# Attention edges of a graph layer: looked-up logits by head, exponentials written into PSUM rows, a shorter final chain

## Chip, cores and metric

The kernel is one program on one core of a Trainium2 chip. The metric is the device time of that core in microseconds. Before the change it was run three times: 1822.0, 1820.07 and 1823.82 us, median 1822.0.

## What is computed

A graph network with 3125 nodes of 256 channels runs through four blocks: a graph convolution with a gate, a mixture of 4 experts whose router is a small graph attention (GAT) layer, a second graph attention with edge features, and a mixture of 8 experts. The change lies in the second block's router, which the reference writes as:

```python
h = (x_flat @ W_gat).reshape(M, HEADS, NUM_EXPERTS)
a_src = (h * att_src).sum(-1)
a_dst = (h * att_dst).sum(-1)
e = jax.nn.leaky_relu(a_src[src] + a_dst[dst], negative_slope=0.2)
ee = jnp.exp(e - e_max[dst])
denom = jax.ops.segment_sum(ee, dst, num_segments=M)
agg = jax.ops.segment_sum(h[src] * alpha[:, :, None], dst, num_segments=M).reshape(M, HEADS * NUM_EXPERTS) + b_gat
scores = _layernorm(agg, ln_gamma, ln_beta).reshape(M, HEADS, NUM_EXPERTS).mean(1)
```

with 4 heads, 4 experts, 32768 edges in no order, `alpha = ee / denom[dst]`, and a loop edge for each node. The two best scores of a node pick its experts.

## The kernel before, in words

Nodes are kept as P = 125 partitions of J = 25 nodes: node = 25 * hi + lo. `block_gat_tables` makes a table `h_table` of 20 floats (HF) a node in DRAM: 16 values of h (HX) and the 4 source logits. It also makes `c.a_dst`, the 4 destination logits, and `c.most`, the largest source logit of each head. `block_gat_edges` (from L820 on) then takes the edges in B2 = 32 steps. A step is G2 = 8 groups of 128 edges, one edge a partition. No scheduler is at work: each engine's program is written out, and semaphores order them.

- SP loads a line with the high digits of the destinations, one line a step, in two buffers (L880). After the last of them it loads the expert weights (`c.wts.load`).
- POOL issues 8 indirect gathers a step from `h_table` by source node (L893), in a ring of S2 = 4 slots. It waits for `ring_free` of four steps ago.
- PE, `look(i)` (L927): one-hot of the high digit times `a_b`, which is a_dst as three bf16 parts. It gives, for each edge, the logits of all 25 nodes of its partition: 100 numbers an edge in PSUM (`looked`).
- DVE, `find(i)`: `looked` times the one-hot of the low digit (L986, two halves of 400), then a sum over the 25 nodes (L991), which gives `a_dst_e`.
- DVE, `logits(i)`: `cap` = a_dst_e + most (L996), the wait for the gathers, `logit` = ring + a_dst_e (L998), a leaky ReLU of each (L1000, L1001), `below` = logit - cap (L1003).
- ACT: `ex` = exp(below) (L902).
- DVE, `payloads(i - 1)`: a step later, the copy of ex into `rows` (L1007), h times ex into `rows` (L1008), the one-hot of the high digit (L1011), and the payload of 500 numbers an edge, low one-hot times rows (L1014). `rows` and `hi_row` lie in the PSUM tensor `beside`.
- PE, `add_up(i)` (L935): 8 matmuls of 128x500 in fp32 that add the payload to `ps_sum`.

DVE's order in a step is written out in `step`:

```python
compare((k + 1) % 2, ...)
find(i, k % 2)
logits(i, k % 2, k % S2, ...)
payloads(i + (-1), (k - 1) % 2, (k - 1) % S2)
```

where `compare` (L980) makes the high one-hot of the next step in bf16 from SP's line. PE's order is look(i + 2), add_up(i). After the loop DVE turns the sums into scores (L1038 to L1061: loop edges added, divided by the denominators, layer norm, mean over heads), `top2_gates` picks two experts, and a barrier ends the block. On DVE, `link(...)` around an operation makes the next one wait for its completion.

Of the kernel before, what the change touches and what calls it, by code (L numbers as in the profile page):

```python
# [14 lines left out]
BF16 = mybir.dt.bfloat16  # L15
# [6 lines left out]
P = 125  # L22
J = N // P
# [791 lines left out]
def block_gat_edges(nc, c, io):  # L815


    with ExitStack() as ctx:
# [27 lines left out]
        stat = m.sb("stat", [P, 4, J])  # L846
        score = m.sb("score", [P, J, NE0])
# [5 lines left out]
        rows = beside[:, 0:2 * G2 * HF].rearrange("q (s g f) -> q s g f", s=2, f=HF)  # L853
        hi_row = beside[:, 2 * G2 * HF:2 * G2 * HF + P]
# [8 lines left out]
        with nc.Block() as block:  # L863
# [88 lines left out]
            def _(v):  # L952
# [13 lines left out]
                three_parts(v, link, [a_b[:, i, :, :] for i in range(3)], a_rest[:], c.a_dst[:])  # L966
# [16 lines left out]
                def find(i, s):  # L983
                    v.wait_ge(s_["looked_up"], i + 1)
                    for half in range(2):
                        ins = v.tensor_tensor(found[:, s, half * 4:half * 4 + 4, :, :],  # L986
                                              looked[s][:, half, 0:4 * J * HEADS].rearrange("q (g j h) -> q g j h", g=4, j=J),
                                              spread(lo_hot[:, some(i * G2 + half * 4, 4), :], 3, [Q2, 4, J, HEADS]), ALU.mult)
                    ins.then_inc(s_["looked_free"], 1)
                    v.wait_ge(s_["looked_free"], i + 3)  # L990
                    v.tensor_reduce(a_dst_e[:, s, :, :], found[:, s, :, :, :].rearrange("q g j h -> q g h j"), AX_X, ALU.add).then_inc(s_["found_done"], 1)  # L991

                def logits(i, s, slot, seen):

# [7 lines left out]
                    v.wait_ge(s_["logit_chain"], i * 4 + 4)  # L1002
                    v.tensor_tensor(below[:, s, :, :], logit[:, s, :, :], cap[:, s, :, :], ALU.subtract).then_inc(s_["exp_ready"], 1)  # L1003

                def payloads(i, s, slot):
                    v.wait_ge(s_["exp_done"], i + 1)
                    v.tensor_copy(rows[:, s, :, HX:HF], ex[:, s, :, :])  # L1007
                    v.tensor_tensor(rows[:, s, :, 0:HX].rearrange("q t (h e) -> q t h e", e=NE0), ring[:, slot, :, 0:HX].rearrange("q t (h e) -> q t h e", e=NE0),  # L1008
                                    spread(ex[:, s, :, :], 3, [Q2, G2, HEADS, NE0]), ALU.mult).then_inc(s_["ring_free"], 1)
# [6 lines left out]
                                    spread(rows[:, s, :, :], 2, [Q2, G2, J, HF]), ALU.mult).then_inc(s_["payload_ready"], 1)  # L1016
# [967 lines left out]
```

## Time and profile before

| | |
|---|---|
| median of three runs | 1822.0 us (1820.07 to 1823.82) |
| the profiled execution | 1818.5 us, its span 1816.7 us |
| busy over the span | PE 1238.9 us (68%), DVE 1270.8 us (70%), POOL 912.3 us (50%), ACT 336.4 us (19%) |
| edge loop, 257.0 to 610.35 us | PE 277.81, DVE 311.81, POOL 249.65, ACT 8.90 us busy; granted PE clock 0.90 of full |
| chain behind it, 610.35 to 626.0 us | DVE 13.93 us busy, PE 0 |

The page of the profile gives busy time for each engine over the whole span. The engines take turns at being the limit in the four blocks, so the shares say little about one stage. The windows above are the stage that the change touches. In rows of a timeline the first number is the start in us from the span's start, the second the duration; in brackets stands the idle time of the engine before it and who ended it.

### The profile page before, as it was taken

The page shows a single profiled execution, that of the slowest core. Times are in us where ns is not written, and L with a number is a line of the kernel's source. Part 1 is how long each engine was busy: PE and PEld are TensorE (multiplying, and loading weights), DVE is VectorE, ACT ScalarE, POOL GpSimd, SP SyncE. Part 2 cuts the span into 40 slices and gives each one's busy share as a digit, 9 for nine tenths or more (in the row PEclk, how much of TensorE's full clock was granted, in tenths as well). Part 3 has the DMA queues.
Part 4 walks back from the last instruction along what each step waited for, and adds up shares of the span by engine and source line. Part 5 has one row for each costly group of instructions (what it writes and reads, how often), then busy time and mean ns, then how long its engine had stood idle before and what let it go on. Part 6 is the DMA issues. An engine that isn't in the chain of part 4 may idle for free. (4 is left out here: it accounts for less than half of the span.)

```text
span 1816.7 us, 29009 instructions
## 1 busy us (share of the span) xinstructions
PE 1238.9 (68%) x8183; PEld 906.8 (50%) x8184; DVE 1270.8 (70%) x2900; ACT 336.4 (19%) x775; POOL 912.3 (50%) x914
## 2 busy tenths in 40 slices
PE   2567445888888489997163666766666646699990
PEld 0366343444444178996142333344444326699990
DVE  5966847999999667775825888866666675544444
ACT  1202200000000024443130111111111102244440
POOL 2000037777776046664027777777777720355540
PEclk9655557999999789999585898877777765799995
DMA  5043031121214024444649744344343327122227
GB/s 133 3 161 119 1 103 37 31 37 31 36 31 123 12 77 135 134 137 136 180 149 345 182 108 108 106 107 108 106 107 107 106 63 256 38 73 69 72 64 220
DMA packets 81807, 188.49 MB, mean 104 GB/s; under 512 B 20770, under 2 KB 38824, under 8 KB 81056
## 3 DMA queue, kind: packets, MB, share of 16 engines
q0 software_dynamic: 38960, 86.81, 18.5%
q1 hardware_dynamic: 42756, 100.68, 17.9%
q8 instruction: 30, 0.49, 0.1%
q14 instruction: 61, 0.50, 0.1%
HBM read 156.44 MB, written 31.39 MB: 103 GB/s over the span
## 5 line engine op out<-in xcount | busy, mean ns | idle before, releaser
L1664 POOL DMA_INDIRECT windows_ring<-z_table,tables_src_i x415 | 399.2, 962 | 175.6 <-issue 123.3
L1688 PE MATMUL windows_part<-windows_ring,windows_prob 128*125 128x257 f32 x830 | 318.4, 519 | 156.2 <-DVE windows_acc L1781 139.6
L1688 PEld LDWEIGHTS windows_part<-windows_ring,windows_prob 128*125 128x125 f32 x830 | 184.2, 249 | 290.1 <-issue 264.7
L893 POOL DMA_INDIRECT gat_edges_ring<-h_table,gat_edges_src_i x256 | 249.7, 975 | 88.1 <-issue 77.7
L935 PE MATMUL gat_edges_ps_sum<-gat_edges_payload,gat_edges_hi_hot 128*125 128x500 f32 x512 | 240.2, 625 | 60.3 <-DVE gat_edges_payload L1014 60.2
L1326 PEld LDWEIGHTS L_ffn_ps_h<-L_ffn_xs_t,L_ffn_w_now 128*128 128x128 f32 x1728 | 210.4, 194 | 17.1 <-DVE L_ffn_w_now L1391 6.1
L1326 PE MATMUL L_ffn_ps_h<-L_ffn_xs_t,L_ffn_w_now 128*128 128x128 f32 x1728 | 214.8, 278 | 5.5 <-DVE L_ffn_xs_t L1396 3.6
L1287 POOL DMA_INDIRECT L_ffn_xs<-x_rows,L_ffn_from_i x108 | 121.0, 1121 | 184.4 <-DVE L_ffn_to_i L1139 152.1
L1336 PE MATMUL L_ffn_ps_y<-L_ffn_w_all,L_ffn_hidden_s 128*128 x864 | 204.0, 379 | 0.0
L1298 POOL DMA_INDIRECT y_rows<-L_ffn_y,L_ffn_to_i x108 | 126.7, 1173 | 145.6 <-DVE L_ffn_y L1408 145.6
L935 PEld LDWEIGHTS gat_edges_ps_sum<-gat_edges_payload,gat_edges_hi_hot 128*125 128x125 f32 x512 | 100.2, 201 | 180.0 <-issue 115.1
L1781 DVE TENSOR_TENSOR windows_acc<-windows_part,windows_acc 125x257 f32 x415 | 176.8, 426 | 18.5 <-PE windows_part L1688 2.2
L1768 DVE TENSOR_SCALAR windows_prob<-windows_node_row,tables_dst,windows_ex 128x125 f32<-128x125 f32 x415 | 165.3, 399 | 0.6 <-ACT windows_ex L1701 0.3
L1336 PEld LDWEIGHTS L_ffn_ps_y<-L_ffn_w_all,L_ffn_hidden_s 128*128 128x128 f32 x864 | 155.9, 190 | 16.8
L1368 ACT ACTIVATE L_ffn_hidden_s<-L_ffn_ps_h,L_ffn_w_now 128x128 f32<-128x128 f32 x432 | 123.5, 369 | 219.6 <-PE L_ffn_ps_h L1326 219.6
L1014 DVE TENSOR_TENSOR gat_edges_payload<-gat_edges_lo_hot,gat_edges_beside 128x4000 f32<-128x4000 f32 (+1 forms) x32 | 138.0, 4313 | 0.0
L1408 DVE TENSOR_TENSOR L_ffn_y<-L_ffn_ps_y,L_ffn_b_all 128x256 f32<-128x256 f32 x108 | 45.9, 425 | 97.0 <-PE L_ffn_ps_y L1336 95.6
L766 POOL PARTITION_ALL_REDUCE most<-most_of x1 | 0.4, 390 | 212.6 <-DVEq L811 212.6
L1391 DVE COPY L_ffn_w_now<-L_ffn_w_all 128x1028 f32 x108 | 75.5, 699 | 38.2 <-issue 34.2
L1701 ACT ACTIVATE windows_ex<-windows_below 128x6 f32<-128x6 f32 x70 | 14.5, 207 | 472.4 <-DVE windows_below L1765 472.4
L1761 DVE TENSOR_TENSOR windows_logit<-windows_ring,windows_ad 128x6 f32<-128x6 f32 x70 | 11.7, 167 | 101.8 <-DMA windows_ring<-z_table,tables_src_i 77.3
L1368 ACT ACT_TABLE_LOAD x54 | 69.3, 1283 | 51.1 <-PE L_ffn_ps_y L1336 44.0
(396 smaller groups left out, 1481.4 us busy)
## 6 DMA issues: line engine op xcount, KB each, us to landing
windows_dst_line<-dst_line_dram SPq DMA_DIRECT2D x24, 576.0 KB
gcn_hi_line<-hi_line_dram SPq DMA_DIRECT2D x26, 512.0 KB, 4.7
L_ffn_attr<-in_edge_attr_dram SPq DMA_DIRECT2D x50, 250.0 KB
L_ffn_w_all<-in_L_ffn_W_dram SPq DMA_DIRECT2D x24, 512.0 KB
gat_edges_hi_line<-hi_line_dram SPq DMA_DIRECT2D x32, 250.0 KB
windows_ring<-z_table,tables_src_i POOLq DMA_INDIRECT x415, 2.8
L_ffn_y_back<-y_rows SPq DMA_DIRECT2D x10, 560.0 KB
gat_edges_ring<-h_table,gat_edges_src_i POOLq DMA_INDIRECT x256, 2.4
```

The source lines that it names most:

```text
L893: pool.indirect_dma_start(ring[:, slot, u, :], None, c.h_table, at).then_inc(gathered[slot], 16)
L935: ins = pe.matmul(ps_sum[:, 0:J * HF], hi_hot[:, s, g, :], payload[:, s, g, :], start=False, stop=False, skip_group_check=True)
L1014: v.tensor_tensor(payload[:, s, :, :].rearrange("q g (j f) -> q g j f", f=HF), spread(lo_hot[:, some(i * G2, G2), :], 3, [Q2, G2, J, HF]), ...
L1287: pool.indirect_dma_start(xs[:, t % XS, :], None, c.x_rows, bass.IndirectOffsetOnAxis(ap=from_i[:, t:t + 1], axis=0)).then_inc(xs_in[t % X ...
L1298: pool.indirect_dma_start(c.y_rows, bass.IndirectOffsetOnAxis(ap=to_i[:, t:t + 1], axis=0), y[:, t % YB, :], None).then_inc(y_out[t % YB], 16)
L1326: ins = pe.matmul(ps_h[s][:, h * 128:(h + 1) * 128], w1_now[:, s, k * hc * 128 + h * 128:k * hc * 128 + (h + 1) * 128], xs_t[:, s, k, :], ...
L1336: ins = pe.matmul(ps_y[s][:, 0:D], hidden[:, s, h, :], w2[:, bass.ds(e, 1), h, :].squeeze(1), start=(h == 0), stop=(h == hc - 1))
L1368: ins = act.activation(hidden[:, s, h, :], ps_h[s][:, h * 128:(h + 1) * 128], ACT.Gelu, bias=w1_now[:, s, up_w + h:up_w + h + 1])
L1664: pool.indirect_dma_start(ring[:, s, u, :], None, c.z_table, at).then_inc(gathered[s], 16)
L1688: ins = pe.matmul(part[bank][:, 0:D + 1], prob[:, half, u, :], ring[:, s, u, 0:D + 1], start=True, stop=True)
L1768: v.tensor_scalar(prob[:, half, u, :], node_row[:], tab.dst[:, some(g * UW + u, 1)], ex[:, half, u:u + 1], ALU.is_equal, ALU.mult).then_in ...
L1781: v.tensor_tensor(row, part[(s * UW + u) % PART][:, 0:D + 1], row, ALU.add).then_inc(part_free, 1)
```

## The change

The looked-up logits, `found` and `a_b` are laid out with the heads outside and the 25 nodes side by side. ACT writes the exponentials straight into the rows in PSUM; `rows` becomes two tensors, in the two `turned` tensors, which are free by then. `cap` and `logit` become two halves of one tile with one leaky ReLU. In the closing chain, work that needs no sums moves ahead of the wait for them, the sums are read from PSUM by the adds, and the layer norm's scaling is applied after the mean over heads (the means of gamma and beta are folded in).

```diff
-        logit = m.sb("logit", [Q2, 2, G2, HEADS])
-        cap = m.sb("cap", [Q2, 2, G2, HEADS])
+        logit = m.sb("logit", [Q2, 2, 2, G2, HEADS])
-        found = m.sb("found", [Q2, 2, G2, J, HEADS])
+        found = m.sb("found", [Q2, 2, G2, HEADS, J])
-        a_b = m.sb("a_b", [P, 3, J, HEADS], BF16)
+        a_b = m.sb("a_b", [P, 3, HEADS, J], BF16)
-        rows = beside[:, 0:2 * G2 * HF].rearrange("q (s g f) -> q s g f", s=2, f=HF)
-        hi_row = beside[:, 2 * G2 * HF:2 * G2 * HF + P]
+        rows = [turned[s][:, 0:G2 * HF].rearrange("q (g f) -> q g f", f=HF) for s in range(2)]
+        hi_row = beside[:, 0:P]
...
-                        act.activation(ex[:, s, :, :], below[:, s, :, :], ACT.Exp).then_inc(s_["exp_done"], 1)
+                        act.activation(rows[s][:, :, HX:HF], below[:, s, :, :], ACT.Exp).then_inc(s_["exp_done"], 1)
...
-                three_parts(v, link, [a_b[:, i, :, :] for i in range(3)], a_rest[:], c.a_dst[:])
+                three_parts(v, link, [a_b[:, i, :, :] for i in range(3)], a_rest[:], c.a_dst.rearrange("p j h -> p h j"))
...
-                    v.tensor_reduce(a_dst_e[:, s, :, :], found[:, s, :, :, :].rearrange("q g j h -> q g h j"), AX_X, ALU.add).then_inc(s_["found_done"], 1)
+                    v.tensor_reduce(a_dst_e[:, s, :, :], found[:, s, :, :, :], AX_X, ALU.add).then_inc(s_["found_done"], 1)
...
-                    v.wait_ge(s_["logit_chain"], i * 4 + 2)
-                    v.scalar_tensor_tensor(cap[:, s, :, :], cap[:, s, :, :], 0.2, cap[:, s, :, :], ALU.mult, ALU.max).then_inc(s_["logit_chain"], 1)
-                    v.scalar_tensor_tensor(logit[:, s, :, :], logit[:, s, :, :], 0.2, logit[:, s, :, :], ALU.mult, ALU.max).then_inc(s_["logit_chain"], 1)
+                    v.wait_ge(s_["logit_chain"], i * 2 + 1)
+                    v.scalar_tensor_tensor(logit[:, s, :, :, :], logit[:, s, :, :, :], 0.2, logit[:, s, :, :, :], ALU.mult, ALU.max).then_inc(s_["logit_chain"], 1)
...
-                    v.tensor_copy(rows[:, s, :, HX:HF], ex[:, s, :, :])
...
-                                    spread(ex[:, s, :, :], 3, [Q2, G2, HEADS, NE0]), ALU.mult).then_inc(s_["ring_free"], 1)
+                                    spread(rows[s][:, :, HX:HF], 3, [Q2, G2, HEADS, NE0]), ALU.mult).then_inc(s_["ring_free"], 1)
...
+                v.wait_ge(s_["self_done"], 1)
+                link(v.tensor_tensor(by_head(sq[:]), by_head(c.h[:, :, 0:HX]), spread(own[:, 2, :, :], 3, [P, J, HEADS, NE0]), ALU.mult))
+                link(v.tensor_scalar(params[:, 1:3, :], params[:, 1:3, :], 1.0 / HEADS, None, ALU.mult))
+                link(v.tensor_reduce(shift[:], params[:, 2, :].rearrange("p (h e) -> p e h", e=NE0), AX_X, ALU.add))
                 v.wait_ge(s_["all_summed"], 1)
-                link(v.tensor_copy(agg[:], ps_sum[:, 0:J * HF].rearrange("p (j f) -> p j f", f=HF)))
+                v.tensor_tensor(agg[:, :, 0:HX], summed[:, :, 0:HX], sq[:], ALU.add)
...
-                link(v.tensor_scalar(mu, mu, 1.0 / HX, None, ALU.mult))
-                link(v.tensor_tensor(a16, a16, spread(mu, 2, [P, J, HX]), ALU.subtract))
+                link(v.scalar_tensor_tensor(a16, spread(mu, 2, [P, J, HX]), -1.0 / HX, a16, ALU.mult, ALU.add))
...
+                link(v.tensor_tensor(a16, a16, spread(params[:, 1, :], 1, [P, J, HX]), ALU.mult))
+                link(v.tensor_reduce(score[:], a16.rearrange("p j (h e) -> p j e h", e=NE0), AX_X, ALU.add))
                 v.wait_ge(s_["std_ready"], 1)
                 link(v.reciprocal(rs, sd))
-                link(v.tensor_tensor(a16, a16, spread(rs, 2, [P, J, HX]), ALU.mult))
-                link(v.tensor_tensor(a16, a16, spread(params[:, 1, :], 1, [P, J, HX]), ALU.mult))
-                link(v.tensor_tensor(a16, a16, spread(params[:, 2, :], 1, [P, J, HX]), ALU.add))
-                link(v.tensor_reduce(score[:], a16.rearrange("p j (h e) -> p j e h", e=NE0), AX_X, ALU.add))
-                link(v.tensor_scalar(score[:], score[:], 1.0 / HEADS, None, ALU.mult))
+                link(v.tensor_tensor(score[:], score[:], spread(rs, 2, [P, J, NE0]), ALU.mult))
+                link(v.tensor_tensor(score[:], score[:], spread(shift[:], 1, [P, J, NE0]), ALU.add))
```

DVE, one step of the loop, from the reduce of the looked-up logits to the compare of the next step, before:

```order
L991 TENSOR_REDUCE gat_edges_a_dst_e<-gat_edges_found 128x32
L996 TENSOR_TENSOR gat_edges_cap<-gat_edges_a_dst_e,most 128x32
L998 TENSOR_TENSOR gat_edges_logit<-gat_edges_ring,gat_edges_a_dst_e 128x32
L1000 SCALAR_TENSOR_TENSOR gat_edges_cap<-gat_edges_cap 128x32
L1001 SCALAR_TENSOR_TENSOR gat_edges_logit<-gat_edges_logit 128x32
L1003 TENSOR_TENSOR gat_edges_below<-gat_edges_logit,gat_edges_cap 128x32
L1007 COPY gat_edges_beside<-gat_edges_ex 128x8x4
L1008 TENSOR_TENSOR gat_edges_beside<-gat_edges_ring,gat_edges_ex 128x8x16
L1011 TENSOR_TENSOR gat_edges_hi_hot<-gat_edges_dst_hi,gat_edges_beside 128x1000
L1014 TENSOR_TENSOR gat_edges_payload<-gat_edges_lo_hot,gat_edges_beside 128x4000
L980 TENSOR_SCALAR gat_edges_hi_hot_t<-gat_edges_hi_line,col 125x1024
```

and with the change:

```order
L990 TENSOR_REDUCE gat_edges_a_dst_e<-gat_edges_found 128x32
L995 TENSOR_TENSOR gat_edges_logit<-gat_edges_a_dst_e,most 128x32
L997 TENSOR_TENSOR gat_edges_logit<-gat_edges_ring,gat_edges_a_dst_e 128x32
L999 SCALAR_TENSOR_TENSOR gat_edges_logit<-gat_edges_logit 128x64
L1001 TENSOR_TENSOR gat_edges_below<-gat_edges_logit 128x32
L1005 TENSOR_TENSOR gat_edges_turned<-gat_edges_ring,gat_edges_turned 128x8x16
L1008 TENSOR_TENSOR gat_edges_hi_hot<-gat_edges_dst_hi,gat_edges_beside 128x1000
L1011 TENSOR_TENSOR gat_edges_payload<-gat_edges_lo_hot,gat_edges_turned 128x4000
L979 TENSOR_SCALAR gat_edges_hi_hot_t<-gat_edges_hi_line,col 125x1024
```

Two operations of a step are gone, and the ReLU covers 64 elements. The order of the rest is the same.

DVE, the closing chain with the change, from the last payload to the first operation that reads the variance's root. The first three rows below the payload stand ahead of the wait for the sums, and the multiply and reduce (L1052, L1053) ahead of the reciprocal that waits for ACT's root:

```order
L1011 TENSOR_TENSOR gat_edges_payload<-gat_edges_lo_hot,gat_edges_turned 128x4000
L1034 TENSOR_TENSOR gat_edges_sq<-h_nodes,gat_edges_own 125x400
L1036 TENSOR_SCALAR gat_edges_params<-gat_edges_params 125x32
L1037 TENSOR_REDUCE gat_edges_shift<-gat_edges_params 125x4
L1040 TENSOR_TENSOR gat_edges_agg<-gat_edges_ps_sum,gat_edges_sq 125x25x16
L1041 TENSOR_TENSOR gat_edges_agg<-gat_edges_ps_sum,gat_edges_own 125x25x4
...
L1050 TENSOR_REDUCE gat_edges_stat<-gat_edges_sq 125x25
L1051 TENSOR_SCALAR gat_edges_stat<-gat_edges_stat 125x25
L1052 TENSOR_TENSOR gat_edges_agg<-gat_edges_agg,gat_edges_params 125x25x16
L1053 TENSOR_REDUCE gat_edges_score<-gat_edges_agg 125x100
L1055 RECIPROCAL gat_edges_stat<-gat_edges_stat 125x25
```

Before, the product with `own` stood behind the wait and behind a copy of the sums (L1038), and three operations of 400 elements stood between the reciprocal and the reduce.

## Rows read from the trace of the kernel before

**Rows 1.** The gather's line: forms and counts, then who waited for it (us, times).
```profile
L893 POOL DMA_INDIRECT gat_edges_ring<-h_table,gat_edges_src_i x256: 940/945/6769, 257.1 to 583.5; - x128
...
  DVE gat_edges_logit L998: 23.1, 14
```

**Rows 2.** Timeline of DVE, step 23, and the compare that begins the next two.
```profile
502.87 0.48 DVE L980 TENSOR_SCALAR gat_edges_hi_hot_t<-gat_edges_hi_line,col 125x1024 bf16<-125x1024 bf16 x1
...
504.35 1.58 DVE L991 TENSOR_REDUCE gat_edges_a_dst_e<-gat_edges_found 128x32 f32<-128x800 f32 x1
...
507.30 0.19 DVE L998 TENSOR_TENSOR gat_edges_logit<-gat_edges_ring,gat_edges_a_dst_e 128x32 f32<-128x32 f32 x1 [1.14 <-DMA gat_edges_ring<-h_table,gat_edges_src_i]
507.52 0.19 DVE L1000 SCALAR_TENSOR_TENSOR gat_edges_cap<-gat_edges_cap 128x32 f32<-128x32 f32 x1
...
507.85 0.19 DVE L1003 TENSOR_TENSOR gat_edges_below<-gat_edges_logit,gat_edges_cap 128x32 f32<-128x32 f32 x1
507.96 0.18 DVE L1007 COPY gat_edges_beside<-gat_edges_ex 128x32 f32<-128x32 f32 x1
508.06 0.29 DVE L1008 TENSOR_TENSOR gat_edges_beside<-gat_edges_ring,gat_edges_ex 128x128 f32<-128x128 f32 x1
...
513.60 0.48 DVE L980 TENSOR_SCALAR gat_edges_hi_hot_t<-gat_edges_hi_line,col 125x1024 bf16<-125x1024 bf16 x1
...
523.10 0.48 DVE L980 TENSOR_SCALAR gat_edges_hi_hot_t<-gat_edges_hi_line,col 125x1024 bf16<-125x1024 bf16 x1
```

**Rows 3.** Timeline of POOL: the last gather of steps 1, 23, 25 and 31.
```profile
281.93 0.95 POOL L893 DMA_INDIRECT gat_edges_ring<-h_table,gat_edges_src_i  x1 [0.30 <-issue]
...
503.11 1.05 POOL L893 DMA_INDIRECT gat_edges_ring<-h_table,gat_edges_src_i  x1 [0.30 <-issue]
...
523.24 1.15 POOL L893 DMA_INDIRECT gat_edges_ring<-h_table,gat_edges_src_i  x1 [0.30 <-issue]
...
583.53 0.95 POOL L893 DMA_INDIRECT gat_edges_ring<-h_table,gat_edges_src_i  x1 [0.30 <-issue]
```

**Rows 4.** Timeline of DVE: the first logit operation of steps 1, 29, 30 and 31.
```profile
284.32 0.19 DVE L998 TENSOR_TENSOR gat_edges_logit<-gat_edges_ring,gat_edges_a_dst_e 128x32 f32<-128x32 f32 x1 [4.66 <-DMA gat_edges_ring<-h_table,gat_edges_src_i]
...
569.26 0.19 DVE L998 TENSOR_TENSOR gat_edges_logit<-gat_edges_ring,gat_edges_a_dst_e 128x32 f32<-128x32 f32 x1 [0.84 <-DMA gat_edges_ring<-h_table,gat_edges_src_i]
...
579.15 0.18 DVE L998 TENSOR_TENSOR gat_edges_logit<-gat_edges_ring,gat_edges_a_dst_e 128x32 f32<-128x32 f32 x1
...
588.24 0.19 DVE L998 TENSOR_TENSOR gat_edges_logit<-gat_edges_ring,gat_edges_a_dst_e 128x32 f32<-128x32 f32 x1
```

**Rows 5.** PE's sums of payloads: form (min/median/max ns), then timeline, last row two sums.
```profile
L935 PE MATMUL gat_edges_ps_sum<-gat_edges_payload,gat_edges_hi_hot x512: 582/582/1198, 290.8 to 609.5; 128*125 128x500 f32 x171
...
513.73 8.40 PE L935 MATMUL gat_edges_ps_sum<-gat_edges_payload,gat_edges_hi_hot 128*125 128x500 f32 x16 [2.67 <-DVE gat_edges_payload L1014]
...
553.24 6.97 PE L935 MATMUL gat_edges_ps_sum<-gat_edges_payload,gat_edges_hi_hot 128*125 128x500 f32 x16 [1.44 <-DVE gat_edges_payload L1014]
...
594.67 15.37 PE L935 MATMUL gat_edges_ps_sum<-gat_edges_payload,gat_edges_hi_hot 128*125 128x500 f32 x32 [2.13 <-DVE gat_edges_payload L1014]
```

**Rows 6.** Timeline of DVE's closing chain: first operation, variance, reciprocal, reduce over heads, first memset.
```profile
610.35 0.68 DVE L1038 COPY gat_edges_agg<-gat_edges_ps_sum 125x500 f32<-125x500 f32 x1 [10.10 <-issue]
...
617.25 0.18 DVE L1054 TENSOR_SCALAR gat_edges_stat<-gat_edges_stat 125x25 f32<-125x25 f32 x1
617.72 0.31 DVE L1056 RECIPROCAL gat_edges_stat<-gat_edges_stat 125x25 f32<-125x25 f32 x1 [0.29 <-ACT gat_edges_stat L904]
...
619.89 0.84 DVE L1060 TENSOR_REDUCE gat_edges_score<-gat_edges_agg 125x100 f32<-125x400 f32 x1
...
621.04 0.08 DVE L711 MEMSET gat_edges_top_order<- 125x1 f32 x4
```

**Rows 7.** Reduces of adjacent elements: one in the experts' block, one in the closing chain.
```profile
659.57 0.82 DVE L1426 TENSOR_REDUCE L_ffn_attr_out<-L_ffn_attr 100x10 f32<-100x640 f32 x1
...
L1053 DVE TENSOR_REDUCE gat_edges_stat<-gat_edges_sq 125x25 f32<-125x400 f32 x1 | 0.6, 570 | 0.0
```

More of the change, by code:

```diff
@@ L986, in find @@
                         ins = v.tensor_tensor(found[:, s, half * 4:half * 4 + 4, :, :],
-                                              looked[s][:, half, 0:4 * J * HEADS].rearrange("q (g j h) -> q g j h", g=4, j=J),
-                                              spread(lo_hot[:, some(i * G2 + half * 4, 4), :], 3, [Q2, 4, J, HEADS]), ALU.mult)
+                                              looked[s][:, half, 0:4 * J * HEADS].rearrange("q (g h j) -> q g h j", g=4, j=J),
+                                              spread(lo_hot[:, some(i * G2 + half * 4, 4), :], 2, [Q2, 4, HEADS, J]), ALU.mult)
@@ L989, in find @@
                     ins.then_inc(s_["looked_free"], 1)
                     v.wait_ge(s_["looked_free"], i + 3)
-                    v.tensor_reduce(a_dst_e[:, s, :, :], found[:, s, :, :, :].rearrange("q g j h -> q g h j"), AX_X, ALU.add).then_inc(s_["found_done"], 1)
+                    v.tensor_reduce(a_dst_e[:, s, :, :], found[:, s, :, :, :], AX_X, ALU.add).then_inc(s_["found_done"], 1)
                 def logits(i, s, slot, seen):
                     v.wait_ge(s_["found_done"], i + 1)
-                    v.tensor_tensor(cap[:, s, :, :], a_dst_e[:, s, :, :], spread(c.most[:], 1, [Q2, G2, HEADS]), ALU.add).then_inc(s_["logit_chain"], 1)
+                    v.tensor_tensor(logit[:, s, 1, :, :], a_dst_e[:, s, :, :], spread(c.most[:], 1, [Q2, G2, HEADS]), ALU.add)
@@ L1002, in logits @@
-                    v.wait_ge(s_["logit_chain"], i * 4 + 4)
-                    v.tensor_tensor(below[:, s, :, :], logit[:, s, :, :], cap[:, s, :, :], ALU.subtract).then_inc(s_["exp_ready"], 1)
+                    v.tensor_tensor(logit[:, s, 0, :, :], ring[:, slot, :, HX:HF], a_dst_e[:, s, :, :], ALU.add).then_inc(s_["logit_chain"], 1)
+                    v.wait_ge(s_["logit_chain"], i * 2 + 1)
+                    v.scalar_tensor_tensor(logit[:, s, :, :, :], logit[:, s, :, :, :], 0.2, logit[:, s, :, :, :], ALU.mult, ALU.max).then_inc(s_["logit_chain"], 1)
@@ L1005, in payloads @@
+                    v.wait_ge(s_["logit_chain"], i * 2 + 2)
+                    v.tensor_tensor(below[:, s, :, :], logit[:, s, 0, :, :], logit[:, s, 1, :, :], ALU.subtract).then_inc(s_["exp_ready"], 1)
                 def payloads(i, s, slot):
                     v.wait_ge(s_["exp_done"], i + 1)
-                    v.tensor_copy(rows[:, s, :, HX:HF], ex[:, s, :, :])
-                    v.tensor_tensor(rows[:, s, :, 0:HX].rearrange("q t (h e) -> q t h e", e=NE0), ring[:, slot, :, 0:HX].rearrange("q t (h e) -> q t h e", e=NE0),
-                                    spread(ex[:, s, :, :], 3, [Q2, G2, HEADS, NE0]), ALU.mult).then_inc(s_["ring_free"], 1)
+                    v.tensor_tensor(rows[s][:, :, 0:HX].rearrange("q t (h e) -> q t h e", e=NE0), ring[:, slot, :, 0:HX].rearrange("q t (h e) -> q t h e", e=NE0),
+                                    spread(rows[s][:, :, HX:HF], 3, [Q2, G2, HEADS, NE0]), ALU.mult).then_inc(s_["ring_free"], 1)
@@ L1015, in payloads @@
                                     spread(lo_hot[:, some(i * G2, G2), :], 3, [Q2, G2, J, HF]),
-                                    spread(rows[:, s, :, :], 2, [Q2, G2, J, HF]), ALU.mult).then_inc(s_["payload_ready"], 1)
+                                    spread(rows[s], 2, [Q2, G2, J, HF]), ALU.mult).then_inc(s_["payload_ready"], 1)
                 def step(i, k, rounds):
```

13 lines of the change are left out of this document (5 added, 8 removed).

## The prediction

> **What bounds the kernel now.** I first located the edited code in the span. The loop over the 32 steps of the attention edges starts with the first gather at 257.1 us and its sums are ready at 610.3 us; a closing chain on DVE follows. Everything after that is behind a barrier, so a shorter edge block moves the rest of the program earlier one for one. Averages mislead here: DVE is busy 311.8 of the loop's 353.3 us, and so it looks like the bound.
>
> The view of the gather's line says otherwise [rows 1]: 256 gathers, 0.945 us each, and only DVE's first logit operation ever waits for them (23.1 us in 14 times). The reader is to see that this wait exists at all: an engine that sets the pace never waits for its input. POOL's timeline [rows 3] gives the pace. The last gather of step 1 starts at 281.93, that of step 31 at 583.53: 301.6 us over 30 steps, 10.05 us a step. A gather takes 0.94 us and the issue gap behind it 0.30 us, so eight of them need 10.0 us, and POOL never stops between. DVE's own work in a step, with nothing waited for, is about 9.5 us: in [rows 2] one compare starts at 502.87 and the next at 513.60, 10.73 us, of which 1.14 us are the wait for the gathers. So **POOL bounds the loop** at 10.05 us a step, DVE would need 9.5, and DVE catches its slack up in a wait every second or third step.
>
> Only behind the last wait for a gather does DVE's speed count. That wait ends at 569.26 [rows 4] (step 29); steps 30 and 31 then start their logits at 579.15 and 588.24 with no wait. From there PE takes over: its last two sums start when payload 30 is written, 594.67 [rows 5], and run 15.37 us as one piece, because payload 31 is finished 5.6 us after payload 30 (from the copy at 507.96 to the compare at 513.60 in [rows 2]) while one sum takes 6.97 us. Then comes DVE's closing chain, 610.35 to 621.04 [rows 6], with nothing beside it.
>
> **The change, part by part.** (a) The looked-up logits by head first. The reduce of 800 elements reads with a stride of four elements now and takes 1.58 us [rows 2]. What does it take with its 25 elements side by side? [rows 7] have reduces of adjacent elements: 640 in 0.82 us, 400 in 0.57 us, so 1.04 us per 1000 and 0.15 us fixed: an estimate of 0.98 us for 800, **0.60 us less**. The strided reduce of 400 that remains in the closing chain takes 0.84 us [rows 6] against 0.57 us, which says that the stride is what costs. Bounds: 0.98 us if all of the excess is stride, 1.58 us if none is. I take 0.98. Taking a table apart into three parts now reads a_dst strided, once, before the loop: at most 0.2 us, which delays at most the one long gather of 6.77 us, which stands beside DVE's one-hot build ahead of the loop; I put 0.1 us on the path.
>
> (b) Exponentials written into the rows. ACT writes them in PSUM beside DVE's work; they are read one step later, so ACT's own time is covered by 9 us of other work. DVE loses the copy: it starts 0.10 us before the next operation [rows 2], so 0.10 us less. The payload's first multiply reads its second input from PSUM. Its price is not shown in that form; a PSUM read of 500 elements takes 0.68 us and SBUF work on 400 takes 0.57 us [rows 6, 7], just the 0.1 us that 100 more elements cost, so I take nothing extra. The Trainium skill ("VectorE: DVE Perf Modes", the TRN2 errata table) puts a PSUM source at 120 cycles against 58, which speaks against this edit: 0.065 us a step, and 0.13 us twice more behind the last wait. By it the sum would be 5.8 instead of 6.0; the rows do not agree with it.
>
> (c) One leaky-ReLU operation for cap and logit. Before, from the logit to the copy: 507.30 to 507.96, 0.66 us. Now one add (0.22 us to its dependent), one operation on 64 elements (0.22 us plus 0.03 us for 32 more), one subtract (0.11 us): 0.58 us, so 0.1 us less.
>
> Together DVE's step falls from 9.5 to 8.7 us. **Cover:** in the loop this is worth nothing, because POOL still needs 10.05 us: DVE waits about 1.3 us in every step for gathers instead of 1.1 to 1.4 us in some. What is late next is again the gather. If that cover were gone (POOL faster than 8.7 us) it would be worth 0.8 us a step.
>
> **The tail.** From the wait's end at 569.26 each DVE step is 0.8 us shorter, twice, where nothing else is late. Step 30: 578.35 instead of 579.15. Step 31: DVE is ready at 586.65 instead of 588.24. Are its gathers there? They are issued at 583.53 + 0.95 = 584.48, and have landed by 588.24 at the latest (no wait then). In step 1, with no other load under way, landing took 1.44 us (281.93 + 0.95 to 284.32 [rows 3, 4]); in step 23, beside a load of the high digits, 3.14 us (504.16 to 507.30). Step 31 has no such load beside it: 585.9, before DVE is ready. With 3.1 us it would be 587.6 and the gain 0.65 us. I take **1.6 us**, range 0.6 to 1.7.
>
> Then PE. Its last two sums take 15.37 us where two at full clock take 2 x 6.97 less 0.14 of overlap, 13.8 us. The rows show when: after an idle of 1.44 us a sum takes 6.97 us, after 2.67 us 8.40 us, and after the 2.13 us before the last two 1.5 us is lost [rows 5] (a matmul record is 582 ns at 2.4 GHz and 1198 ns at 1.2 GHz, the two ends of the form's row there). Now DVE's last step is 8.3 us long instead of 9.09 (579.15 to 588.24), and PE's idle before the last two sums falls from 2.13 to 1.3 to 1.7 us, nearer to 1.44. I take full clock: **1.45 us less**. Bounds: 0 and 1.5.
>
> (d) The closing chain, 10.69 us from 610.35 to 621.04. From the wait for the sums to the variance, 6.90 us: the copy out of PSUM goes (0.68 and 0.03 to the next), the product with own moves ahead of the wait, where DVE was idle for 10.1 us (0.57 and 0.04), the first add has no link behind it (0.11), and scale-then-subtract becomes one operation (0.22): 1.65 us less. From the variance on, 3.79 us (617.25 to 621.04): it was 0.47 to the root, 0.34 reciprocal, three multiplies or adds of 400 (3 x 0.61), the reduce 0.87 and the scale 0.28. Now: 0.11, one multiply 0.61 and the reduce 0.87 with the root taken beside them, reciprocal 0.34, two operations on 100 elements (0.26 by the estimate of (a), 0.30 each with the link): 2.53 us, 1.26 us less. **Together 2.9 us**. The two small operations on the parameters and the moved product (together about 1.1 us) lie in DVE's 10.1 us of idle. Bounds 2.6 to 3.0.
>
> Sum: 1.6 + 1.45 + 2.9 = 5.95, less 0.1 before the loop, plus nothing in the loop: **about 6 us**. The profiled execution took 1818.5 us (span 1816.7), so it would take 1812.5; the median of the runs shown is 1822.0, 3.5 us above it, and the forecast is made on that: 1816.0 us. What a measurement of this kernel can tell from no change is about 0.2%, 3.6 us.
>
> **Rivals.** (1) *The tail does not shorten.* If the last gathers land 3.1 us late and PE's clock falls all the same, 0.6 + 0 + 2.9 less 0.1 leaves 3.4 us: 1818.6, no change that can be told. If the gathers as a whole come up to 2 us later through the port (next rival, mildly), the tail's gain is gone likewise. For it: landing beside loads is 3.1 us [rows 2, 3]; PE's limit between 1.44 and 2.13 us of idle is not seen. Chance 0.24.
>
> (2) *Slower: DVE and POOL collide in every step.* A gather is longer than 0.95 us where DVE's compare on bf16 stands across its start: compare 502.87, gather 503.11, 1.05 us; compare 523.10, gather 523.24, 1.15 us [rows 2, 3]. At 513.60, inside a gather, it costs 0.03. All such delays now make 301.6 less 30 x 9.99 = 1.9 us. So far DVE drifts against POOL; now it waits for a landing in each step, and the compare falls at one fixed phase: landing 3.14 + 6.1 us behind it (6.30 less 0.2) = 9.25 us after the end of a gather, when the next step's last gather starts at 9.05. If the phase locks where the whole compare is in the way, 31 x 0.48 = 14.9 us, less the 1.9 of now, less the 6 gained: 7 us slower, 1829. It decides for slower (over 3.6) from 0.37 us a step. Against it: the worst delay seen is 0.21 us, which would make 31 x 0.21 = 6.5 us, 4.6 more than now, a net gain of 1.4 us. The Trainium skill ("SBUF — State Buffer", "Who interferes with whom") says that DVE in a two-port mode and GpSimd exclude each other for the whole instruction, whoever comes first; by that rule the full 0.48 us could be paid. Chance of slower 0.08.
>
> (3) *The layout gives nothing* (the reduce stays near 1.58 us). Then the tail gains 0.4 us, PE's idle is 1.9 us, and the whole is 3.2 to 4.7 us: 1818. Chance 0.05.
>
> (4) *The loop is DVE's after all*, POOL's pace following DVE's through the ring. Then 31 x 0.8 = 25 us come on top: 1791. Against it: POOL shows no wait for DVE after the first gather. Chance 0.02.
>
> **Numbers.** Forecast (gain 4 to 8): 0.61. Faster by over 0.2%: 0.61 + 0.02 + half of rival 3 = 0.66. Within: 0.24 and the other half, 0.26. Slower: 0.08. The range is 1811.5 to 1821.5: below, the full sum with 2 us for the medians of three, which spread over 1820.1 to 1823.8, and a loop that loses its 1.9 us of collisions; above, the gain of the closing chain alone, less a rival 2 in its mild form.
>
> **What would show it.** Right: the reduce near 0.98 us; DVE's wait for gathers in nearly all steps, with 30 to 40 us in total instead of 23.1; the last gather again near 583.5; the last two sums 13.8 us in one piece; DVE from the sums to the first memset of the gates 7.8 us. Wrong: a last gather beyond 586, gathers of 1.15 us or more in most steps, sums of 8.4 us or more at the end, or a loop shorter by more than 5 us.

## The result and the profile after

The changed kernel takes **1811.84 us** (median of nine runs, 1808.25 to 1812.86). The kernel before has a median of 1817.76 us in nine runs (1812.88 to 1823.82): three of them are the runs shown ahead of the prediction, whose median of 1822.0 was high. The two medians lie 5.9 us apart. The ratio over all runs is 0.9959 with a 95% interval of 0.9944 to 0.9974, which is 7.5 us. A second timing, `after_again` below, gave 0.9974 (0.9964 to 0.9984), which is 4.7 us; its medians lie 3.9 us apart. The profiled execution took 1810.62 us, its span 1808.8.

The gather's line of the changed kernel, forms and counts, then who waited for it:

```profile
L892 POOL DMA_INDIRECT gat_edges_ring<-h_table,gat_edges_src_i x256: 940/944/7146, 255.5 to 580.7; - x128
...
  DVE gat_edges_logit L997: 45.3, 21
```

DVE waits twice as long as before (45.3 against 23.1 us, 21 times against 14 [rows 1]) for gathers that take the same 0.944 us. That is the sign of work taken away beside an engine that sets the pace. In the further traces of the same two kernels (below) these waits sum to 25.7 and 23.4 us before and 41.3 us after.

The timeline of DVE, step 29, the last one that waits, then the logits of steps 30 and 31:

```profile
562.84 0.99 DVE L990 TENSOR_REDUCE gat_edges_a_dst_e<-gat_edges_found 128x32 f32<-128x800 f32 x1
563.86 0.19 DVE L995 TENSOR_TENSOR gat_edges_logit<-gat_edges_a_dst_e,most 128x32 f32<-128x32 f32 x1
566.70 0.19 DVE L997 TENSOR_TENSOR gat_edges_logit<-gat_edges_ring,gat_edges_a_dst_e 128x32 f32<-128x32 f32 x1 [2.64 <-DMA gat_edges_ring<-h_table,gat_edges_src_i]
566.92 0.24 DVE L999 SCALAR_TENSOR_TENSOR gat_edges_logit<-gat_edges_logit 128x64 f32<-128x64 f32 x1
567.20 0.19 DVE L1001 TENSOR_TENSOR gat_edges_below<-gat_edges_logit 128x32 f32<-128x32 f32 x1
567.30 0.29 DVE L1005 TENSOR_TENSOR gat_edges_turned<-gat_edges_ring,gat_edges_turned 128x128 f32<-128x128 f32 x1
...
575.45 0.19 DVE L997 TENSOR_TENSOR gat_edges_logit<-gat_edges_ring,gat_edges_a_dst_e 128x32 f32<-128x32 f32 x1
...
583.84 0.18 DVE L997 TENSOR_TENSOR gat_edges_logit<-gat_edges_ring,gat_edges_a_dst_e 128x32 f32<-128x32 f32 x1
```

The reduce takes 0.99 us where it took 1.58 [rows 2]. From the first logit operation to the multiply of the rows it is 0.60 us instead of 0.76. The multiply takes 0.29 us whether its second input lies in SBUF or, now, in PSUM. From step 29 to step 31 DVE needs 8.75 and 8.39 us where it needed 9.89 and 9.09 [rows 4].

The timeline of POOL has the last gathers of steps 1 and 31, to be held against [rows 3]:

```profile
280.71 0.94 POOL L892 DMA_INDIRECT gat_edges_ring<-h_table,gat_edges_src_i  x1 [0.30 <-issue]
...
580.69 0.94 POOL L892 DMA_INDIRECT gat_edges_ring<-h_table,gat_edges_src_i  x1 [0.30 <-issue]
```

They lie 299.98 us apart instead of 301.60. Leaving the long third gather aside, 14 gathers took over 0.97 us before and 5 do now. PE's timeline shows the last two sums, 1.7 us shorter than in [rows 5]:

```profile
590.10 13.68 PE L934 MATMUL gat_edges_ps_sum<-gat_edges_payload,gat_edges_hi_hot 128*125 128x500 f32 x32 [1.36 <-DVE gat_edges_payload L1011]
```

And DVE's closing chain, at the places of [rows 6]; from the first row to the last it is 7.77 us instead of 10.69, and nothing waits at the reciprocal, which before stood idle 0.29 us for ACT's root:

```profile
604.09 0.57 DVE L1040 TENSOR_TENSOR gat_edges_agg<-gat_edges_ps_sum,gat_edges_sq 125x400 f32<-125x400 f32 x1 [7.60 <-PE gat_edges_ps_sum L947]
...
609.33 0.18 DVE L1051 TENSOR_SCALAR gat_edges_stat<-gat_edges_stat 125x25 f32<-125x25 f32 x1
...
610.88 0.31 DVE L1055 RECIPROCAL gat_edges_stat<-gat_edges_stat 125x25 f32<-125x25 f32 x1
...
611.86 0.08 DVE L711 MEMSET gat_edges_top_order<- 125x1 f32 x4
```

Cut at the same places in each trace, the edge block (first gather to first memset of the gates) reads as follows. The columns `again` and `third` are further executions of the same two kernels (below).

| stretch, us | before | again | third | after | again |
|---|---|---|---|---|---|
| first gather to last gather of step 1 | 24.8 | 24.8 | 24.8 | 25.2 | 25.2 |
| that to the last gather of all (30 steps) | 301.6 | 302.9 | 302.0 | 300.0 | 300.2 |
| to the start of the last two sums | 11.1 | 10.9 | 10.9 | 9.4 | 9.3 |
| the last two sums | 15.37 | 13.68 | 15.36 | 13.68 | 13.68 |
| from the first operation behind the sums to the first memset | 10.7 | 10.7 | 10.7 | 7.8 | 7.8 |
| whole block | 363.9 | 363.2 | 364.0 | 356.3 | 356.4 |

The block is 7.3 us shorter, by the means of its columns: +0.4 at the start, -2.1 in the 30 steps, -1.6 in the tail, -1.1 in the last two sums, -2.9 in the chain. The first timing's interval, 4.7 to 10.2 us, holds the block's 7.3; the second's, 2.9 to 6.5 us, ends just short of it. Outside the block the code is the same, and its stretches differ between executions: from the block's end to the next stage's first statistics it is 270.1, 269.7 and 269.8 us in the three traces before, and 268.9 and 273.6 in the two after. All that lies outside the block takes 1452.8, 1446.5 and 1450.0 us before, 1452.5 and 1454.8 us after: a spread larger than the effect, in which no gain or loss of the change can be seen.

### The profile page after: what moved, and what is told of

The parts are those of the page before. It is cut to its first block and busy times, and to the rows that moved or that the text cites. A ratio compares the mean times of both kernels' runs of the same rounds, so it can differ in the third digit from the quotient of the medians.

```text
span 1808.8 us, 28946 instructions
## 1 busy us (share of the span) xinstructions
PE 1233.7 (68%) x8183; PEld 905.1 (50%) x8184; DVE 1245.7 (69%) x2835; ACT 335.6 (19%) x775; POOL 910.9 (50%) x914
## 5 line engine op out<-in xcount | busy, mean ns | idle before, releaser
L1684 PE MATMUL windows_part<-windows_ring,windows_prob 128*125 128x257 f32 x830 | 314.4, 517 | 159.8 <-DVE windows_acc L1777 144.0
L934 PE MATMUL gat_edges_ps_sum<-gat_edges_payload,gat_edges_hi_hot 128*125 128x500 f32 x512 | 235.8, 616 | 58.7 <-DVE gat_edges_payload L1011 58.7
L1011 DVE TENSOR_TENSOR gat_edges_payload<-gat_edges_lo_hot,gat_edges_turned 128x4000 f32<-128x4000 f32 (+1 forms) x32 | 138.1, 4316 | 0.0
```

Of the source, the lines that this page charges most:

```text
L934: ins = pe.matmul(ps_sum[:, 0:J * HF], hi_hot[:, s, g, :], payload[:, s, g, :], start=False, stop=False, skip_group_check=True)
L1011: v.tensor_tensor(payload[:, s, :, :].rearrange("q g (j f) -> q g j f", f=HF), spread(lo_hot[:, some(i * G2, G2), :], 3, [Q2, G2, J, HF]), ...
L1684: ins = pe.matmul(part[bank][:, 0:D + 1], prob[:, half, u, :], ring[:, s, u, 0:D + 1], start=True, stop=True)
```

## Experiments

**`layout_only`**, **`chain_only`** and **`rows_relu_only`** are the kernel before with part (a), part (d) and parts (b) and (c) alone. The edits are those of the diff.

```diff
-        found = m.sb("found", [Q2, 2, G2, J, HEADS])
+        found = m.sb("found", [Q2, 2, G2, HEADS, J])
-                    v.tensor_reduce(a_dst_e[:, s, :, :], found[:, s, :, :, :].rearrange("q g j h -> q g h j"), AX_X, ALU.add).then_inc(s_["found_done"], 1)
+                    v.tensor_reduce(a_dst_e[:, s, :, :], found[:, s, :, :, :], AX_X, ALU.add).then_inc(s_["found_done"], 1)
...
```

> The kernel before with part (a) alone, the looked-up logits by head first. Theory 1 (POOL sets the loop's pace, DVE counts only behind the last gather): the reduce 0.99 us as in the changed kernel; loop pace unchanged by DVE's 0.6 us, only collisions can move it (301.6 us for 30 steps before, 300.0 in the changed kernel); from the last gather's start to the start of the last two sums 11.14 less 1.2 = 9.9 us; PE's idle before these 1.5 us instead of 2.13, so they run at full clock, 13.7 instead of 15.4 us; closing chain unchanged at 10.7 us. In all about 3 us faster than before. Theory 2 (DVE's shorter step moves the loop itself): the gain grows with the steps, 31 x 0.6 = 19 us. Theory 3 (the clock at the last two sums is chance, not PE's idle): they take 15.4 us again in about half of such kernels.

> The kernel before with the new closing chain alone. Theory 1: everything up to the sums as before, collisions included (301.6 us for 30 steps, 11.1 us tail, 15.4 us for the last two sums); from the first operation behind the sums to the first memset of the gates 7.8 instead of 10.7 us; 2.9 us faster. Theory 2 and 3 say the same of the chain; the rival here is that a shorter chain only exposes ACT's table load for the square root or the exponential, which would leave a wait of up to 1.3 us and 1.6 us of gain.

> The kernel before with parts (b) and (c) alone: exponentials into PSUM rows, one leaky ReLU for cap and logit. DVE's step 0.2 us shorter. Theory 1: tail 11.14 less 0.4 = 10.75 us; PE's idle before the last two sums 1.9 us, between the 1.74 us behind which a sum ran at full clock in the changed kernel and the 2.13 us behind which it did not, so 13.7 or 15.4 us open; chain unchanged. In all 0.4 to 2.1 us faster. Theory 2: 31 x 0.2 = 6 us faster. If the collisions of DVE's compare with the gathers depend on the length of DVE's step, their sum (1.6 us more before than after) lies between the two here.

| | ratio to before (95%) | 30 steps | tail | idle, last two sums | chain | block |
|---|---|---|---|---|---|---|
| layout_only | 0.9993 (0.9981 to 1.0005) | 302.0 | 12.0 | 1.92, 13.68 | 10.7 | 363.9 |
| chain_only | 0.9989 (0.9976 to 1.0002) | 302.3 | 12.7 | 2.53, 13.68 | 7.8 | 361.5 |
| rows_relu_only | 0.9995 (0.9984 to 1.0005) | 300.4 | 12.2 | 2.35, 13.68 | 10.7 | 362.0 |

None of the three ratios can be told from 1, so these parts are read from the traces. The reduce at 0.99 us and the chain at 7.77 us stand alone as they do together, and the chain's rival fell: no wait for a table load appeared. No loop became shorter by DVE's saving (19 or 6 us), so theory 2 fell. But the tails were 1.0 to 1.7 us *longer* than the 11 us of the kernel before, not shorter. The trace of `layout_only` shows why. DVE's product of step 31:

```profile
586.64 1.06 DVE L986 TENSOR_TENSOR gat_edges_found<-gat_edges_looked,gat_edges_lo_hot 128x400 f32<-128x400 f32 x2 [2.15 <-PE gat_edges_looked L927]
```

and PE's sum and look-up of that time:

```profile
575.60 9.93 PE L935 MATMUL gat_edges_ps_sum<-gat_edges_payload,gat_edges_hi_hot 128*125 128x500 f32 x16 [4.58 <-DVE gat_edges_payload L1014]
585.37 1.24 PE L927 MATMUL gat_edges_looked<-gat_edges_a_b,gat_edges_hi_hot_t 125*128 125x100 bf16 x24
```

DVE's step 31 waits 2.15 us for PE's look-up. PE had sat idle for 4.58 us, since one step's gathers landed late beside the load of the expert weights. Its next sum took 9.93 us instead of 6.97 and pushed the look-up back. In the kernel before the late gathers and the slow sum of 9.92 us fall one step earlier (565.28), where DVE loses only 0.27 us. The same happened in `chain_only` (0.94 us of waiting) and `rows_relu_only` (1.73 us). In these three traces DVE waited for late gathers at step 29 alone (2.70 to 3.65 us), in the nine other traces with all gathers at steps 28 and 29. So the tail has a term of up to 2 us that depends on which steps the late gathers delay.

**`pe_filled`** tests the PE clock at the last two sums. It is the kernel before with PE kept busy ahead of them:

```diff
+                for _ in range(8):
+                    pe.matmul(ps_sum[:, 0:J * HF], c.zeros_b[0:Q2, 0:P], c.zeros_b[:, 0:1].broadcast_to([Q2, J * HF]), start=False, stop=False, skip_group_check=True)
                 for s in range(2):
                     add_up(B2 - 2 + s, s)
```

> The kernel before with eight matmuls of zeros (bf16, 500 columns) added ahead of the last two sums, where PE sits idle for 2.13 us. Theory 1 (the idle is what lets the clock fall): the last two sums take 13.7 us instead of 15.4 from the same start, all else as before: 1.6 us faster. Theory 3 (chance or the time of day of the clock): 15.4 us as before, no gain.

The last two sums took 13.68 us behind 0.43 us of idle, as theory 1 has it, but the kernel was no faster: ratio 1.0000 (0.9991 to 1.0010), with an edge block of 362.5 us. And three kernels above ran them in 13.68 us behind 1.92 to 2.53 us of idle. That asked for the same kernel again.

**`before_again`, `before_third`, `after_again`** are unchanged copies.

> The kernel before once more, for its trace. In the first trace the last two sums took 15.37 us behind 2.13 us of idle on PE; in two single-part kernels they took 13.68 us behind 2.35 and 2.53 us. If PE's idle sets the clock there (theory 1), this is 15.4 us again. If it is the moment at which the idle falls (theory 3), the number changes from execution to execution of the same kernel: 13.7 or 15.4 us. The edge block from the first gather to the first memset of the gates was 363.9 us.

> The kernel before a third time, same question: theory 1 says 15.4 us for the last two sums, theory 3 either. The spread of the three edge blocks tells how far one trace can be trusted: under 0.5 us by theory 1, up to 3 us by theory 3.

> The changed kernel once more, timed in five rounds. Theory 1: ratio 0.996 as before, edge block 356.3 us, 30 steps of gathers in 300.0 us, last two sums 13.68 us behind 1.36 us of idle. Theory 3: the closing chain is 7.8 us again, the rest may differ by 1 to 2 us.

The last two sums in PE's timeline of `before_again`:

```profile
592.38 13.68 PE L935 MATMUL gat_edges_ps_sum<-gat_edges_payload,gat_edges_hi_hot 128*125 128x500 f32 x32 [2.12 <-DVE gat_edges_payload L1014]
```

and of `before_third`:

```profile
592.60 15.36 PE L935 MATMUL gat_edges_ps_sum<-gat_edges_payload,gat_edges_hi_hot 128*125 128x500 f32 x32 [2.13 <-DVE gat_edges_payload L1014]
```

One kernel, one idle of 2.12 to 2.13 us, two results: theory 1 as stated fell, and theory 3 holds for idles of this length. Over all traces with the full number of gathers, 4 of 6 idles of 1.92 to 2.53 us were followed by 13.68 us and 2 by 15.4; all 5 idles of 1.36 or 1.37 us were followed by 13.68 us. The sums inside the loop say the same with more cases. Over all 14 traces none of 179 single sums behind an idle under 2.1 us took more than 6.97 us; behind 2.1 to 2.5 us 8 of 17 did, behind 3 to 6 us all 13. By these counts the change's shorter idle takes the risk away. That is worth 1.1 us on average over three executions, not a sure 1.45. What decides between the two outcomes behind 2.1 us stays open.

`after_again` gave 0.9974 and a block of 356.4 us.

**`layout_rows_relu`** is the changed kernel with the old closing chain.

> The changed kernel with the old closing chain (parts a, b and c without d). Theory 1: edge block 356.3 plus 2.9 = 359.2 us, closing chain 10.7 us, gathers as in the changed kernel (300.0 us for 30 steps) and behind the last gather 9.4 us to the last two sums. Alone, (a) and (b, c) gave nearly nothing up to the last two sums, since step 31 waited there for PE's look-up behind a slow sum; if it is chance which step that hits, it may hit here as well, and the tail is 11 to 12 us.

Ratio 0.9976 (0.9963 to 0.9989), 30 steps 300.3 us, tail 9.2, chain 10.7, block 359.4: 3.0 us above the changed kernel, as theory 1 says. The whole kernel's time does not resolve these 3 us (0.9976 against 0.9974); the trace does. (a) with (b) and (c) give what neither gave alone. The late look-up did not appear here, nor in either trace of the changed kernel; that the shorter DVE step is what avoids it was not shown.

**`half_gathers_before`, `half_gathers_after`** take POOL's pace away. Half of the gathers are left out and the ring is filled with zeros once ahead of the loop, so part of the edges have the wrong h and logits.

```diff
-                    for u in range(G2):
+                    for u in range(G2 // 2):
...
-                    logits(i, k % 2, k % S2, rounds * (16 * G2) + 16 * G2 * (k // S2 + 1))
+                    logits(i, k % 2, k % S2, rounds * (16 * G2 // 2) + 16 * G2 // 2 * (k // S2 + 1))
```

> The kernel before with 4 of the 8 gathers of each step left out (half of each ring slot stays zero, so part of the edges have wrong values); DVE, PE and ACT do all their work. Theory 1 (POOL's gathers pace the loop): with 5 us of gathers a step DVE is the bound, 9.5 us a step instead of 10.05, 16 us faster. Theory 2 (DVE paces the loop already): no change.

> The same edit on the changed kernel: 4 of 8 gathers of each step left out. Theory 1: DVE's step of 8.7 us sets the pace, unless PE's 8.2 us a step with a lowered clock does; 40 us faster than the changed kernel, and 31 x 0.8 = 25 us ahead of the kernel before with the same edit, which is what the change saves on DVE and POOL hides. Theory 2: the distance between the two stays near 6 us.

They took 0.9840 (0.9812 to 0.9869) and 0.9720 (0.9687 to 0.9752) of the time before: 1789.34 and 1766.77 us. The blocks took 335.4 and 310.1 us. The first logit operation of `half_gathers_before`, two steps apart:

```profile
400.26 0.19 DVE L999 TENSOR_TENSOR gat_edges_logit<-gat_edges_ring,gat_edges_a_dst_e 128x32 f32<-128x32 f32 x1
...
419.27 0.18 DVE L999 TENSOR_TENSOR gat_edges_logit<-gat_edges_ring,gat_edges_a_dst_e 128x32 f32<-128x32 f32 x1
```

A step is 9.50 us with no wait. The same of `half_gathers_after`:

```profile
400.21 0.18 DVE L998 TENSOR_TENSOR gat_edges_logit<-gat_edges_ring,gat_edges_a_dst_e 128x32 f32<-128x32 f32 x1
...
417.67 0.19 DVE L998 TENSOR_TENSOR gat_edges_logit<-gat_edges_ring,gat_edges_a_dst_e 128x32 f32<-128x32 f32 x1
```

A step is 8.73 us. DVE's step is what the prediction made it, the two kernels stand 25.3 us apart in the block (22.4 us up to the last two sums, 2.9 us in the chain), and with all gathers in place 7.3 us are left. POOL hides the rest.

**`compare_twice`** tests the collisions: the changed kernel with DVE's compare done twice.

```diff
+                    v.tensor_scalar(spare[:, s, :], hi_line[:, s, :], c.col[0:P, 0:1], None, ALU.is_equal)
                     v.tensor_scalar(hi_hot_t[:, s, :], hi_line[:, s, :], c.col[0:P, 0:1], None,
```

> The changed kernel with DVE's compare in bf16 done twice in each step, the first time into a spare tile: 0.4 to 0.5 us more of DVE work a step, under POOL's cover (9.2 against 10.0 us). Theory 1 with collisions (a gather that meets the compare waits for it): gathers longer than 0.97 us appear in more steps, the 30 steps take 1 to 5 us more than 300.0; behind the last gather wait 0.9 us more. Rival (the compare and the gathers do not hold each other up, the lost 1.6 us of the kernel before were something else): gathers stay at 0.94 us and the loop at 300.0 us, only the tail is 0.9 us longer.

The 30 steps took 302.6 us instead of 300.0, though DVE had room. Gathers of over 0.97 us went from 5 to 19 (not counting the long third one). The tail is 0.3 us longer, not 0.9, since only one of the two steps behind the last wait has a compare in it (9.21 and 8.33 us, against 8.75 and 8.39 without the edit). The block takes 359.5 us, the kernel 1815.56 us, 0.9990 (0.9974 to 1.0006) of the kernel before. A compare in DVE's timeline:

```profile
472.65 0.47 DVE L981 TENSOR_SCALAR gat_edges_hi_hot_t<-gat_edges_hi_line,col 125x1024 bf16<-125x1024 bf16 x1
```

and the gather beside it in POOL's:

```profile
472.78 1.16 POOL L893 DMA_INDIRECT gat_edges_ring<-h_table,gat_edges_src_i  x1 [0.30 <-issue]
```

The rival (no hold-up) fell. The same count is 14, 23 and 16 in the three traces of the kernel before and 5 and 6 in those after. Most of the long ones are gathers that start 0.05 to 0.35 us behind the start of a compare: in the eleven traces with all gathers and one compare a step there are 105 such gathers, and 95 are longer than 0.97 us. The kernel before has 36 of them in three traces, the changed one 9 in two.

The traces hold a second collision, with the multiply of the rows. Its second input lies in SBUF before the change and in PSUM after it, and both are fp32. In `before_again`:

```profile
495.58 0.29 DVE L1008 TENSOR_TENSOR gat_edges_beside<-gat_edges_ring,gat_edges_ex 128x128 f32<-128x128 f32 x1
495.64 1.05 POOL L893 DMA_INDIRECT gat_edges_ring<-h_table,gat_edges_src_i  x1 [0.30 <-issue]
```

and in the changed kernel:

```profile
494.44 0.29 DVE L1005 TENSOR_TENSOR gat_edges_turned<-gat_edges_ring,gat_edges_turned 128x128 f32<-128x128 f32 x1
494.48 0.94 POOL L892 DMA_INDIRECT gat_edges_ring<-h_table,gat_edges_src_i  x1 [0.30 <-issue]
```

Over all traces with all gathers, 14 gathers start 0.03 to 0.12 us behind this multiply where both inputs lie in SBUF, and all 14 take 0.97 to 1.06 us; 5 do so where one lies in PSUM, and all 5 take 0.94 us. The copy of ex just ahead of the multiply is gone in the latter too, which these traces do not separate.

Which part of the change quiets the loop can be read off as well. The 30 steps take 301.6 to 302.9 us in the six traces without parts (b) and (c), `layout_only` and `chain_only` among them, and 300.0 to 300.4 us in the five with them, `rows_relu_only` among them (`compare_twice` left out). So the 2 us come with (b) and (c). The second collision makes at most 0.5 us of it in one trace; that the rest is a shifted phase of the compare fits the counts, and why the phase shifts was not shown.

**`low_from_psum`** goes after the largest collision, which all kernels share. The third gather takes 6.8 to 7.15 us beside DVE's one-hot of the low digits. The edit is on the changed kernel:

```diff
-                link(v.tensor_copy(dst_lo[:], turned[0][:]))
-                link(v.tensor_tensor(lo_hot[:], spread(dst_lo[:], 2, [Q2, T2, J]), spread(c.row_b[0:Q2, 0:J], 1, [Q2, T2, J]), ALU.is_equal))
+                link(v.tensor_tensor(lo_hot[:], spread(turned[0][:], 2, [Q2, T2, J]), spread(c.row_b[0:Q2, 0:J], 1, [Q2, T2, J]), ALU.is_equal))
```

> The changed kernel with the one-hot of the low digits built straight from the turned digits in PSUM (fp32) instead of from a bf16 copy in SBUF; this drops the copy. In both kernels the third gather takes 6.8 to 7.1 us instead of 0.94, beside this operation of 6.8 us. If two SBUF inputs on DVE are what holds the gather up, the third gather takes 0.94 us, the last gather and all behind it come 6.2 us earlier, and the kernel is 6 us faster than the changed one, 13 us than before. Rival (the gather waits for something else, or DVE catches POOL up): the third gather stays near 7 us, or the one-hot itself gets slower and nothing is gained.

The one-hot and the third gather in the changed kernel:

```profile
257.78 6.83 DVE L968 TENSOR_TENSOR gat_edges_lo_hot<-gat_edges_dst_lo,row_b 128x6400 bf16<-128x6400 bf16 x1
258.27 7.15 POOL L892 DMA_INDIRECT gat_edges_ring<-h_table,gat_edges_src_i  x1 [0.30 <-issue]
```

and in `low_from_psum`:

```profile
256.81 6.82 DVE L967 TENSOR_TENSOR gat_edges_lo_hot<-gat_edges_turned,row_b 128x6400 bf16<-128x6400 f32 x1
257.76 0.94 POOL L892 DMA_INDIRECT gat_edges_ring<-h_table,gat_edges_src_i  x1 [0.30 <-issue]
```

In the changed kernel the gather ends 0.81 us behind the one-hot, so it was held for the rest of that operation. The one-hot itself takes 6.82 us as before. The first 16 gathers take 19.2 instead of 25.2 us, the 30 steps 300.3, the tail 9.8, the block 351.0 us. The kernel takes 1804.85 us, 0.9924 (0.9899 to 0.9949) of the kernel before: **the fastest version here** that computes everything, by 5.3 us in the block over the changed kernel; 6 were expected. The Trainium skill ("SBUF — State Buffer", "Who interferes with whom") says that a DVE instruction with two SBUF inputs contends with GpSimd reading SBUF, and one with at most one such input outside the two-port modes does not; the trace agrees, 7.15 against 0.94 us. The edit also turns the input from bf16 to fp32, so alone it does not tell place from type. The multiply above, fp32 in both kernels, speaks for the place.

## Why the prediction was right or wrong

- **POOL bounds the loop:** right. With half of the gathers the block is 25.3 us shorter after than before, with all of them 7.3; DVE's saving became waiting. The size of that waiting was off: 45.3 us in 21 of 32 steps, where 30 to 40 us in nearly all steps were forecast.
- **(a) the reduce:** predicted 0.98 us, 0.986 us measured. The extra was all stride. The price of (a) ahead of the loop was put at 0.1 us and came out at 0.4: taking the table apart from a strided a_dst takes 1.71 us instead of 1.34, which moves the one-hot of the low digits back against the gathers, and the third gather is held for 7.15 us instead of 6.77.
- **(b) nothing for a PSUM operand:** right: 0.29 us before and after. The first add of the chain reads 400 elements from PSUM in 0.57 us, what SBUF work on 400 takes [rows 7]. The 62 cycles more that the Trainium skill ("VectorE: DVE Perf Modes", the table of the TRN2 errata) puts on a PSUM source, an estimate of 0.065 us, are not there.
- **(c) the ReLU:** with the copy 0.16 us less by the rows (0.76 to 0.60), predicted about 0.2.
- **The tail:** 1.6 us predicted, 1.6 us measured by the means. The last gathers landed in time: DVE reached its last logits at 583.84 without waiting, and the issue ended at 581.63, so they landed within 2.21 us. What the prediction missed is the rival that `layout_only` showed: a slow sum behind late gathers can cost the tail 2 us through PE's look-up.
- **PE's last two sums:** 1.45 us predicted from the idle before them; 1.7 us in the profiled pair, but 1.1 us on average. The step "after 2.13 us of idle 1.5 us is lost" was read from a single execution, and whether anything is lost is chance: the same kernel lost nothing behind 2.12 us.
- **The closing chain:** 2.9 us predicted, 2.92 us measured.
- **"Plus nothing in the loop":** this term was mis-sized. The 30 steps lost 2.1 us. They were in the prediction as collisions of DVE's compare with gathers (1.9 us), but its sum put the change of them at nothing, and rival 2 had them only grow (phase locked at full overlap); a loop that loses them stood in the range alone. What the traces show is fewer gathers that start just behind a compare, 36 in three traces before and 9 in two after, and none held beside the multiply of the rows. The slower rival's mechanism is real (`compare_twice`), its sign was wrong.
- **The base of the sum:** this is the step that failed. The terms were summed against the profiled execution (1812.5 us from 1818.5), and then "the forecast is made on" the median of three runs, 1822.0, which gave 1816.0. Nine runs put the kernel before at 1817.76, and further runs of it in the three later timings at 1817.25, 1817.39 and 1816.4. So the base was about 4.2 us too high. The 1816.0 stands for a gain of only 1.8 us from the measured base, against 5.9 us measured, and lies 4.2 us above the measured time.
- **How much of the agreement is luck:** the sum of 6 us taken from 1817.76 gives 1811.8, and 1811.84 was measured. That is luck in part. In the block the change gave 7.3 us: 2.1 more in the loop, less 0.3 each ahead of the loop and in PE's last sums. The rest of the program differs by several us between executions and hides the difference.

## What to carry to other kernels

Ask of each saving which engine's wait it turns into: what is worth 25 us where DVE is the limit came out as 7, because it counts only behind the last wait for POOL, and in a chain with nothing beside it. Where POOL issues indirect gathers back to back, look for gathers longer than the rest and for the DVE operation that stands across them; moving one of its inputs to PSUM gave 5.3 us, where the whole change gave 7.3. For effects of a third of a per cent, read stretches of several traces of the same kernel, and put the forecast on the base that will be measured, not on three runs.

## What was not expected of the hardware

- One kernel ran its last two sums in 13.68 and in 15.37 us behind the same 2.12 to 2.13 us of idle on PE. The program and the order of work were the same; what decides is open.
- A DVE operation of 6.83 us with two SBUF inputs held a gather that started 0.49 us into it until it ended, while the compare of 0.48 us never cost a gather more than 0.27 us: at 483.49 in `compare_twice`, in the middle of a gather of 0.94 us, it was the compare that took longer, 0.69 us.
- Gathers that start just behind the multiply of 0.29 us were up to 0.12 us longer where both its inputs lie in SBUF, and not at all where one lies in PSUM.
- A read with a stride of 16 bytes costs a reduce of 800 elements 0.60 us, 0.75 ns an element, on top of 1.04 ns an element.
